# First stage of a fused attention and mixture block: x ahead of the weights, and transposes between the matmul units

**Profiler page.** The page is one execution under the profiler, slowest core; times in us unless marked ns, Lnnn a source line. Parts: engine busy times, 40 slices in busy tenths (PEclk is TensorE's granted clock), DMA queues, the critical chain, the costliest instruction groups (busy, mean ns, idle before and its releaser), DMA issues.

```text
span 1694.1 us, 29032 instructions; the slowest of 8 cores (1684.3 to 1695.0 us)
## 1 busy us (share of the span) xinstructions
PE 1505.0 (89%) x10065; PEld 797.8 (47%) x10065; DVE 658.0 (39%) x1241; ACT 543.5 (32%) x931; POOL 239.7 (14%) x404
## 2 busy tenths in 40 slices
PE   1687999999998999989989998999986999999985
PEld 1343444444454555555555555555553444444442
DVE  4543222221344333344333344334412454455543
ACT  2333211110034554544545454555560111111110
POOL 1111243300111111211111212111120000000000
PEclk9797999999999999999999999999997999999996
DMA  9630022234572102121101212101079133233211
GB/s 221 174 117 1 13 38 38 44 84 89 96 121 42 33 12 44 35 42 33 34 19 35 42 35 42 32 11 36 20 120 225 35 109 108 95 125 125 100 50 74
DMA packets 92921, 116.37 MB, mean 69 GB/s; under 512 B 70640, under 2 KB 74864, under 8 KB 86128
## 3 DMA queue, kind: packets, MB, share of 16 engines
q1 hardware_dynamic: 80448, 75.58, 14.8%
q0 software_dynamic: 12336, 38.94, 14.0%
HBM read 115.70 MB, written 29.36 MB: 86 GB/s over the span
## 4 chain that ended last, share of the span: by engine, by line
PE 69%; DVE 10%; DMA 7%; DVEq 5%; issue 4%; ACT 3%; SPq 0%; POOL 0%; ACTq 0%; POOLq 0%
PE PS L504 19%; PE PS L664 13%; PE PS L588 8%; PE PS L686 5%; PE PS L708 5%; PE PS L688 5%; PE PS L630 3%; DMA AB<-kr_spill 3%; PE PS L599 3%; PE PS L658 2%; DMA attn_spill<-AB 2%; DVEq L951 2%; PE PS L653 2%; DMA AB<-x 2%; DVE AB L914 1%
## 5 line engine op out<-in xcount | busy, mean ns | idle before, releaser
L1071 ACT ACTIVATE AB<-PS,AF 128x512 bf16<-128x512 f32 (+3 forms) x640 | 396.4, 625 | 339.7 <-PE PS L688 320.6
L504 PE MATMUL PS<-AB 128*128 128x512 bf16 x1536 | 339.8, 384 | 5.4 <-ACT AB L973 5.4
L664 PE MATMUL PS<-AB 128*128 128x512 bf16 x1152 | 314.8, 382 | 5.3 <-DVE AB L898 4.9
L686 PE MATMUL PS<-AB 128*128 128x512 bf16 (+3 forms) x640 | 223.6, 349 | 26.4 <-ACT AB L1071 25.6
L588 PE MATMUL PS<-AB 128*128 128x512 bf16 x1024 | 232.2, 381 | 14.1 <-DMA AB<-attn_spill 14.1
L504 PEld LDWEIGHTS PS<-AB 128*128 128x128 bf16 x1536 | 151.7, 99 | 193.2 <-issue 17.9
L708 PE MATMUL PS<-AB 128*128 128x129 bf16 x2176 | 230.4, 221 | 4.5 <-POOL AB L452 4.5
L708 PEld LDWEIGHTS PS<-AB 128*128 128x128 bf16 x2176 | 167.7, 98 | 132.9 <-issue 22.5
L688 PE MATMUL PS<-AB 128*128 128x512 bf16 (+3 forms) x640 | 223.6, 349 | 0.0
L452 POOL TENSOR_TENSOR AB<-AB 128x128 bf16<-128x128 bf16 x256 | 120.5, 478 | 647.3 <-ACT AB L1071 646.2
L664 PEld LDWEIGHTS PS<-AB 128*128 128x128 bf16 x1152 | 111.6, 98 | 131.7 <-issue 11.3
(11 more groups left out here) (100 smaller groups left out, 1095.9 us busy)
## 6 DMA issues: line engine op xcount, KB each, us to landing
AB<-x SPq DMA_DIRECT2D x17, 1024.0 KB, 5.3
AF<-x SPq DMA_DIRECT2D x15, 1024.0 KB, 7.4
AB<-wab POOLq DMA_DIRECT2D x24, 512.0 KB, 5.7
out<-AB SPq DMA_DIRECT2D x9, 1024.0 KB, 4.7
AB<-ow POOLq DMA_DIRECT2D x16, 512.0 KB, 22.6
attn_spill<-AB SPq DMA_DIRECT2D x64, 128.0 KB, 2.0
out<-AF SPq DMA_DIRECT2D x7, 1024.0 KB, 4.4
AB<-qbn POOLq DMA_DIRECT2D x16, 384.0 KB, 6.7
```

The costliest lines, as they stand in the source:

```text
L504: m = e.matmul(PB(2 + u % NU), B(weight_at(n) + 128 * k, 128), B(O_LN1 + 2048 * k + 512 * g, 512), start=(k == 0), stop=(k == 15), skip_gr ...
L664: m = e.matmul(PB(bank), B(w + 128 * k, 128), B(O_QLAT + 2048 * k + 512 * part, 512), start=(k == 0), stop=(k == size - 1), skip_group_che ...
L686: e.matmul(PB(st % 2, o, w), B(A_KN + 2048 * b + 128 * j, 128), B(A_QN + 2048 * b + q0, w), start=True, stop=False, skip_group_check=True)
L1071: e.activation(B(A_P + 512 * (st % NP) + o, w), PB(st % 2, o, w), ACT.Exp, bias=F(F_NB + h % 2, 1), scale=SCALE).then_inc(S["exp_act"], 1)
```

**Timings so far.**

| | us |
|---|---|
| time, median of 3 runs | 1699.48 (1698.13 to 1699.51) |
| the profiled execution, its own time | 1696.84 |
| its span on the core shown (core 0) | 1695.0 |
| spans of the 8 cores | 1684.3 to 1695.0 |
| granted TensorE clock, mean of a core | 0.964 to 0.968 |
| TensorE busy with matmuls, page of the slowest core | 1505.0 (89%) |

**Reference program.**

```python
x = hidden_states                                  # (8, 2048, 2048) f32
n = (x - mean(x)) / sqrt(var(x) + 1e-5)            # layer norm over the last axis
q = rmsnorm(n @ q_a_w) @ q_b_w                     # 2048 -> 1536 -> 16 heads x 192
kv_raw = n @ kv_a_w                                # 2048 -> 512 + 16*64
kv = rmsnorm(kv_raw[..., :512]) @ kv_b_w           # 16 heads x (128 k + 128 v)
k = concat(kv[..., :128], kv_raw[..., 512:])       # 192 a head
x = x + causal_softmax(q k^T / sqrt(192)) v @ o_w
x = x + gated_mixture(layernorm(x))                # top 2 of 32 experts of rank 16
```

**Change tried.** The first two token tiles land before GpSimd issues the weight loads of blocks 0 to 3; blocks 4 and 5 are loaded after the first group's additions of squares, blocks 6 to 8 after that of unit (1, 5). The transposes of a group's tokens move from a run ahead of the group to places between the units of the group before. ScalarE's roots of the layer norm stand ahead of the squares, VectorE's norm of the next tiles ahead of the emptying of the banks, and units (1, 4) and (0, 5) change places. The instructions are the same ones as before, in another order.

```diff
--- before.py
+++ after.py
@@ -121,7 +121,7 @@
 
 
     first = [(0, n) for n in range(4)] + [(1, n) for n in range(4)]
-    first += [(0, 4), (0, 5), (1, 4), (1, 5)]
+    first += [(0, 4), (1, 4), (0, 5), (1, 5)]
     first += [(g, n) for g in (2, 3) for n in range(NE1)]
     return first + [(g, n) for n in range(NE1, NBLK) for g in range(4)]
 
@@ -135,8 +135,8 @@
 
     def t(*cs):
         return [("t", c, half) for c in cs for half in range(2)]
-    order = t(0, 1, 2, 3, 4) + [("kv", 0, 0)] + t(5, 6, 7) + [("kv", 1, 0)]
-    order += t(8, 9, 10, 11) + [("kv", 2, 0)] + t(12, 13, 14, 15) + [("kv", 3, 0)]
+    order = t(0, 1, 2, 3, 4, 5, 6) + [("kv", 0, 0)] + t(7, 8, 9, 10) + [("kv", 1, 0)]
+    order += t(11, 12, 13, 14) + [("kv", 2, 0)] + t(15) + [("kv", 3, 0)]
     return order + [("q", g, 0) for g in range(4)]
 
 
@@ -401,21 +401,20 @@
         def gpsimd_program(e):
             e.dma_start(B(O_ATTRB, NE, 0, NE), attrt).then_inc(S["small"], 16)
             e.dma_start(B(O_WAB, 128, 0, NE), wac).then_inc(S["small"], 16)
+            e.wait_ge(S["x_in1"], 16)
             for n in range(4):
-                pool_load_block(e, n)
-            for n in range(4, NE1):
-                if n == 4:
-                    e.wait_ge(S["x_in3"], 16)
                 pool_load_block(e, n)
             e.memset(BF(O_ONEF, 128), 1.0).then_inc(S["one_rdy"], 1)
             for n in range(1, 4):
                 pool_add(e, 0, n)
-            e.wait_ge(S["x_in3"], 32)
-            for n in range(NE1, NE1 + 3):
+            for n in range(4, NE1):
                 pool_load_block(e, n)
             for g, n in UNITS[4:4 * NE1]:
                 if n not in (0, NQ0):
                     pool_add(e, g, n)
+                if (g, n) == (1, 5):
+                    for k in range(NE1, NE1 + 3):
+                        pool_load_block(e, k)
             for n in range(NE1, NKR):
                 for g in range(4):
                     pool_add(e, g, n)
@@ -523,27 +522,43 @@
             e.wait_ge(S["aw_act"], 1)
             for c in range(4):
                 pe_ln_transposes(e, c)
-            for n in range(4):
-                pe_unit(e, 0, n)
+            pe_unit(e, 0, 0)
+            pe_unit(e, 0, 1)
             pe_ln_transposes(e, 4)
+            pe_unit(e, 0, 2)
+            pe_ln_transposes(e, 5)
+            pe_unit(e, 0, 3)
+            pe_ln_transposes(e, 6)
             e.wait_ge(S["one_rdy"], 1)
             pe_sum(e, "kv", 0)
-            for c in range(5, 8):
-                pe_ln_transposes(e, c)
-            for n in range(4):
+            pe_ln_transposes(e, 7)
+            for n in range(3):
                 pe_unit(e, 1, n)
+            pe_ln_transposes(e, 8)
+            pe_ln_transposes(e, 9)
+            pe_unit(e, 1, 3)
             pe_unit(e, 0, 4)
+            pe_ln_transposes(e, 10)
             pe_sum(e, "kv", 1)
+            pe_unit(e, 1, 4)
+            pe_ln_transposes(e, 11)
             pe_unit(e, 0, 5)
-            pe_unit(e, 1, 4)
             pe_unit(e, 1, 5)
-            for g in (2, 3):
-                for c in range(4 * g, 4 * g + 4):
-                    pe_ln_transposes(e, c)
-                for n in range(5):
-                    pe_unit(e, g, n)
-                pe_sum(e, "kv", g)
-                pe_unit(e, g, 5)
+            pe_unit(e, 2, 0)
+            pe_unit(e, 2, 1)
+            pe_ln_transposes(e, 12)
+            pe_ln_transposes(e, 13)
+            pe_unit(e, 2, 2)
+            pe_unit(e, 2, 3)
+            pe_unit(e, 2, 4)
+            pe_ln_transposes(e, 14)
+            pe_sum(e, "kv", 2)
+            pe_unit(e, 2, 5)
+            pe_ln_transposes(e, 15)
+            for n in range(5):
+                pe_unit(e, 3, n)
+            pe_sum(e, "kv", 3)
+            pe_unit(e, 3, 5)
             for n in range(NE1, NBLK):
                 for g in range(4):
                     pe_unit(e, g, n)
@@ -764,19 +779,19 @@
             dve_ln_pair(e, 0)
             dve_ln_pair(e, 2)
             dve_ln_pair(e, 4)
+            dve_ln_pair(e, 6)
             dve_kv_out(e, 0)
-            dve_ln_pair(e, 6)
             dve_ln_pair(e, 8)
+            dve_ln_pair(e, 10)
             dve_kv_out(e, 1)
             dve_q_out(e, 0, 4)
+            dve_ln_pair(e, 12)
+            dve_q_out(e, 1, 4)
             dve_q_out(e, 0, 5)
-            dve_ln_pair(e, 10)
-            dve_q_out(e, 1, 4)
             dve_q_out(e, 1, 5)
-            dve_ln_pair(e, 12)
+            dve_ln_pair(e, 14)
             dve_kv_out(e, 2)
             dve_q_out(e, 2, 4)
-            dve_ln_pair(e, 14)
             dve_q_out(e, 2, 5)
             dve_kv_out(e, 3)
             dve_q_out(e, 3, 4)
@@ -1014,42 +1029,49 @@
                 act_ln(e, c)
             for c in range(2, 4):
                 act_ln_out(e, c)
-            for n in range(4):
-                act_square(e, 0, n)
             for c in range(4, 6):
                 act_ln(e, c)
+            act_square(e, 0, 0)
+            act_square(e, 0, 1)
             act_ln_out(e, 4)
-            act_scale(e, "kv", 0)
+            act_square(e, 0, 2)
             act_ln_out(e, 5)
             for c in range(6, 8):
                 act_ln(e, c)
-            for c in range(6, 8):
-                act_ln_out(e, c)
+            act_square(e, 0, 3)
+            act_ln_out(e, 6)
+            act_scale(e, "kv", 0)
+            act_ln_out(e, 7)
             for c in range(8, 10):
                 act_ln(e, c)
-            for n in range(4):
+            for n in range(3):
                 act_square(e, 1, n)
-            act_square(e, 0, 4)
-            act_scale(e, "kv", 1)
-            act_square(e, 0, 5)
+            act_ln_out(e, 8)
+            act_ln_out(e, 9)
             for c in range(10, 12):
                 act_ln(e, c)
+            act_square(e, 1, 3)
+            act_square(e, 0, 4)
+            act_ln_out(e, 10)
+            act_scale(e, "kv", 1)
             act_square(e, 1, 4)
-            act_square(e, 1, 5)
-            for c in range(8, 10):
-                act_ln_out(e, c)
-            for c in range(10, 12):
-                act_ln_out(e, c)
+            act_ln_out(e, 11)
             for c in range(12, 14):
                 act_ln(e, c)
-            for n in range(5):
-                act_square(e, 2, n)
-            act_scale(e, "kv", 2)
+            act_square(e, 0, 5)
+            act_square(e, 1, 5)
+            act_square(e, 2, 0)
+            act_square(e, 2, 1)
+            act_ln_out(e, 12)
+            act_ln_out(e, 13)
             for c in range(14, 16):
                 act_ln(e, c)
+            for n in range(2, 5):
+                act_square(e, 2, n)
+            act_ln_out(e, 14)
+            act_scale(e, "kv", 2)
             act_square(e, 2, 5)
-            for c in range(12, 16):
-                act_ln_out(e, c)
+            act_ln_out(e, 15)
             for n in range(5):
                 act_square(e, 3, n)
             act_scale(e, "kv", 3)
```

**Predicted.** The chain feeding TensorE, not its work, was taken to bound the first 190 us. Stretch savings of 39 us at most, less 7 us for remaining waits, left 32 us to go: 1667 us, between 1657 and 1681.

**Effect.** The kernel now needs 2.4% less time.

The changed kernel takes 1657.13 us (median of 4 runs, 1655.63 to 1661.12) against 1698.81 us for the kernel before, 41.7 us less; the ratio is 0.9764, 95% interval 0.9752 to 0.9776 (the quotient of the two medians alone would be 0.9755). Medians and ratios in this document leave out executions in which the cores of one die showed a lower granted clock than the other die's.

The account below looks back on a forecast made before the run.

Parts of the forecast that it names:

- TensorE's work does not bound the first 190 us: Start of the kernel: the chain load x, statistics, root, normalize, transpose, copy sets the pace until about 191 us.
- what is saved there comes off the end: Behind about 191 us TensorE sets the pace, so time saved earlier should shorten the whole almost fully.
- The sum went by stretches: First stage, from the start to the end of the last group: savings of 39 us at most.
- two tiles that land at twice the pace: Before the first unit: x tiles took about 7 us each; two alone at half that save some 7 us.
- The other four: Stretches from first group to second, third, fourth, and the last: 15, 5, 11 and 1 us can go.
- The 7 us kept back for waits that stay: First stage: VectorE normalizes before emptying banks and transposes still wait for copies; 7 us off the 39.
- the transposes of twelve tiles at 2.04 us a tile: Between the groups: 8 transposes counted as 1.02 us, so 8.2 us for the four tiles of each group.
- the order of ScalarE's list adds to it: First group: VectorE waited 15.8 us for a root that ScalarE took only after the squares.
- The way to the other side: Inside the groups: late weights and x7 stall units for more than 39 us, ending near 1706 us; slower 0.03.

**Why the prediction was right.**

The forecast was 1667 us between 1657 and 1681; 1657.13 us was measured. The direction held, and so did the range, by 0.13 us, which is less than the spread of the runs (1655.63 to 1661.12): that it held is luck. The gain came out at 41.7 us where 32 were foretold.

The main cause: TensorE stood waiting for the normalized tokens of the next group of 512, and the largest part of the gain is that VectorE now takes the statistics of the next tiles before it empties the PSUM banks of the last units, with ScalarE's roots placed to match. With x ahead of the weights and the roots of two tiles early, but those statistics still behind the emptying, the kernel took 1685.3 us (0.9903 of before); with them ahead of it, and the transposes still in a run ahead of each group, it took 1664.5 us (0.9775). Measured by the start of the last sum of the first stage, median of the eight cores, that is 19.5 of 43.9 us, and on the core shown 16.9 of 18.1 us of it are idle time of TensorE. The other parts are x ahead of the weights, 9.6 us, the early roots of two tiles, 5.4 us (15.3 us for the two together), and the placing of the transposes between the units, 9.0 us. x ahead of the weights gives the same 9.6 us by itself and on top of all the rest, and with the early roots about the sum of the two. The new order of VectorE's list and the placing were measured only on top of these, so what they would give by themselves is not shown.

Point by point:

- That TensorE's work does not bound the first 190 us, and that what is saved there comes off the end: right. In the medians of the eight cores the stage became 43.9 us shorter and the span 43.4 us; on the core shown 43.8 and 42.6 us, and the 200 us behind the stage hold 198.6 us of busy TensorE before and after. Single cores scatter more: their spans fell by 28.5 to 55.4 us.
- The sum went by stretches, from the start to the first unit, from each group of tokens to the next, and to the end of the last: 7 + 15 + 5 + 11 + 1 us at most. The first was mis-sized: 10.6 us instead of 7. I had counted two tiles that land at twice the pace. But once x came first, all four tiles were there in time: VectorE took the statistics of the third and fourth at 19.85 and 22.83 us without a wait, where the fourth had landed at 33.4 us. The other four came out as set (15.3, 6.2, 10.9 and 1.0 us), but in the middle three this is luck, for two errors offset each other there, as the next point tells.
- The 7 us kept back for waits that stay: right that waits stay, wrong that they come off the sum. TensorE still waited 10.5 us between the units. Against that I had counted the transposes of twelve tiles at 2.04 us a tile, the rate of the lower clock, 24.6 us in all; they took about 13 us, a tile in 1.06 us behind a unit and 1.2 us in two parts. So the price of the transposes was too high by about what the waits took. All transposes together were busy 20.7 instead of 28.0 us. With them still in runs ahead of the groups, but the long waits gone, it was 23.6 us: more of this came from the missing waits than from the new places.
- That the order of ScalarE's list adds to it, read from VectorE's 15.8 us wait for a root: right, but a smaller share than the wait's size suggests. With those roots alone moved, the stage was 5.4 us shorter; TensorE was busy with units during most of the wait.
- The way to the other side, that later weights and the eighth tile, which VectorE now awaits before it empties the first four banks, arrive so late that units stall: not seen. The eighth tile's statistics followed those of the seventh without a gap (43.13 and 46.12 us), the emptying at 56.88 us waited 3.97 us for the scale itself, and no unit waited for a weight or a bank; the next group's waited for a copy of the transposes (2.15 us).

What stays open: VectorE's order and the places of ScalarE's roots that belong to it were moved together, and their shares of the 19.5 us are not known. The placing of the transposes is worth 9.0 us at the end of the stage on the median core, but in whole times the kernels with and without it (0.9764 and 0.9775 of before) cannot be told apart by their intervals, and neither can those with and without x first (0.9764 and 0.9795).

**What to carry to other kernels.**

In an engine's fixed list, an instruction that waits holds up all that stands behind it, as here the emptying held up statistics and these a copy: a step that is ready long before (here statistics of tiles that had landed) belongs ahead of one that needs the end of the current work (emptying behind a sum and a root). Price a wait in such a list by what the bounding engine does meanwhile: of VectorE's 15.8 us about 5 counted. Of TensorE's own waits more counted, but not all: with VectorE's order turned round, waits of 10.4 and 8.8 us went, and their stretches became 6.4 and 8.1 us shorter, since other waits and, in the first, slower matmuls took part of their place. And price moved work at the rate it will have where it goes: four transposed tiles were counted at 8.2 us, and took about half of that once TensorE no longer idled before them.

**What the runs showed of the hardware.**

Not all of the gain is waiting. The same matmuls and transposes of the stage took 10.3 us less busy time, the granted clock going from 0.87 to 0.99 of 2.4 GHz. The 0.99 reads somewhat high: at 33.45 us 31 matmuls still took 9.43 us, where the same number took 6.85 us at 74.33 us. In the kernel before, TensorE ran eight transposes in 1.02 us after it had idled and units at 0.43 us a matmul when it came back from a gap (1.2 GHz), against 0.22 us in the long runs (2.4 GHz). The Trainium skill says in "TensorE: Matmul & The Clock Gate", section "What's actually happening", that "the default state is throttled, and activity releases the throttle"; the trace agrees, with the clock of the stage at 0.87 when 70.1 of 190.8 us were idle and at 0.99 when 36.6 of 147 were. But idle time alone does not order the runs: without x first the stage idled 47.4 of 154.9 us at a clock of 0.96, and without the placing 40.5 of 155.75 us at 0.91.

x ahead of the weights brought no more bandwidth. These are the DMA queues of the first 40 us, packets, MB as they arrive and share of the engines, in the kernel before (first fence) and after (second); q1 loads x and the constants, q0 the weights, which it turns from f32 to bf16, so that each of its MB is two of the source:

```profile
q1 hardware_dynamic: 1440, 6.37, 49.8%
q0 software_dynamic: 767, 2.50, 41.9%
```

```profile
q1 hardware_dynamic: 1541, 7.19, 59.1%
q0 software_dynamic: 655, 2.09, 31.8%
```

Counted at the source, 6.37 + 2 x 2.50 and 7.19 + 2 x 2.09 MB are both 11.4 MB: the same transfer rate in another order started TensorE's units 10.6 us earlier.
